# Row appends two steps apart on the sync engine, row loads eight steps ahead, first expert tiles sixteen steps later, in a one-core graph and mixture-of-experts kernel

## The chip, the cores and the metric

The kernel runs on one core of a Trainium2 chip. The metric is the device time of one execution in microseconds (us), as the median of several runs. The rows shown here come from one further execution that was taken with the hardware profiler.

## The reference, cut to what matters

A graph layer over 6250 nodes (206,250 sorted edges) is followed by a mixture of eight experts, of which each node takes two.

```python
def _L0_gnn_ref(...):
    msgs = v[src] * edge_weight[:, None]
    agg = jax.ops.segment_sum(msgs, dst, num_segments=v.shape[0])
    h = agg + epsilon * v
    h = jax.nn.relu(_layer_norm(h @ w1.T + b1, g1, beta1))
    h = jax.nn.relu(_layer_norm(h @ w2.T + b2, g2, beta2))
    return h

def _L0_ffn_ref(...):
    logits = xt @ Wr + br
    top_p, top_idx = jax.lax.top_k(jax.nn.softmax(logits, axis=-1), TOP_K)
    weights = top_p / top_p.sum(axis=-1, keepdims=True)
    xe = xn[None] * ln_g[:, None, :] + ln_b[:, None, :]
    h = jax.nn.gelu(jnp.einsum('end,edh->enh', xe, W1) + b1[:, None, :], approximate=False)
    y = jnp.einsum('enh,ehd->end', h, W2) + b2[:, None, :]
    ...

x = x + _L0_gnn_ref(_layernorm(x), ...)
x = x + _L0_ffn_ref(_layernorm(x)[None], ...)[0]
```

## The kernel before, in words

**Edges.** The edges are cut into 1612 edge tiles of 128. One edge tile is a *step*. In a step the GpSimd engine (POOL) gathers 128 rows of normed nodes by an indirect DMA (line 562, into a ring of 16 buffers), VectorE (DVE) builds a 128x128 selection (L867), and TensorE (PE) multiplies both into a window sum in PSUM (L631, two matmuls). POOL may run up to 16 gathers ahead of PE: at every fourth step it waits until PE has done step n-12 (L561).

**Nodes.** The 49 node tiles go in 25 pairs (the first is a single tile). A pair starts at its *beat*, a step number; most beats are 64 steps apart. From its beat on, its two graph matmuls, its norms, the router and the choice of experts are spread over some 44 steps on PE, DVE and ScalarE (ACT): L648 and L655 (first product, at the beat and just after), L665 and L673 (second), L681 and L687 (router), L692 to L698 (counts), L707 (its rows sorted by expert, at 40 and 42 steps past the beat). ACT copies the sorted rows out of PSUM (L487).

**Queues of the experts.** For each of the first 23 pairs the sync engine (SP) stores the sorted rows to DRAM (L362), and then *appends* them to the queues of the eight experts, for each node tile and each expert one DMA from DRAM to DRAM (L374) of 128 rows, whose two places it first reads into registers (L372, L373): 16 appends a pair. The first append waits until the stored rows have landed, and the first append of the second node tile waits until the eight of the first have landed, since they overlap in the queue.

**Expert tiles.** Each pair fills about four tiles of 128 rows that are ready for one expert. Tile j has a *turn*, a step at which PE turns its rows (L715); the up products (L727), the gelu (L514) and the down products (L738) come 3 to 11 steps after the turn, DVE takes the output at 13 steps (L1107, L1109), and POOL adds it to the result by an indirect DMA at 27 steps (L587). SP loads a tile's weights (L394) 14 steps before the turn, its rows (L386, tile `x_in`) 6 steps before, its bias (L402) 3 steps after. The row load waits until every append of the tile's pair has landed (L378).

**The order of the work.** Each engine's program is written out in full at build time: `weave` takes, for each engine, the node pairs and expert tiles as generators, which yield the step at which their next piece is due, and writes the pieces in the order of these steps. On PE, DVE and POOL each step itself is also an instruction, so a piece stands behind its step. On SP no step exists: the numbers give only an order, and SP runs through it as fast as its own issue and the semaphores that it waits for allow. In `Plan` the first tile of pair q has its turn at `beat[q] + FIRST_MOE` or later, and tiles are at least 14 steps apart. Three tiles that don't fit before the last edge step are woven around the last pair (`BETWEEN`); the rest stand one after another in a tail (`TAIL`).

Of the kernel before, what the change touches and what calls it, by code (L numbers as in the profile page):

```python
# [22 lines left out]
X_RING = 6  # L23
W_RING = 3
B_RING = 3
FIRST_MOE = 76
LATE_MOE = 62
AMONG = 36
MOE_EVERY = 14
# [44 lines left out]
class Plan:  # L74


    def __init__(self, nodes, edges, experts):
# [33 lines left out]
        for q in range(self.NQ):  # L111
            for k in range(self.new[q]):
                at = max(at + MOE_EVERY, self.beat[q] + (FIRST_MOE if q < self.NS else LATE_MOE))
                self.pair_of.append(q)
# [10 lines left out]
def gnn_moe(nc, x, src_cols, dst_cols, next_dst_cols, weight_cols, epsilon,  # L125
# [19 lines left out]
    with ExitStack() as ctx:  # L145
# [22 lines left out]
        at = 0  # L168
# [13 lines left out]
        at = 0  # L182
# [9 lines left out]
        at = 0  # L192
# [88 lines left out]
        def tiled(view):  # L281
            return view.rearrange("p (t d) -> p t d", d=D)

        def tile_rows(dram, t, n):
            return dram[t * P:(t + n) * P, :].rearrange("(t p) d -> p t d", p=P)
# [8 lines left out]
        def _(sp):  # L294
# [38 lines left out]
            def pair(q):  # L333
                tiles, at = plan.pairs[q], plan.beat[q]
                t, m = tiles[0], len(tiles)
                yield at - 2
                if q:
                    sp.wait_ge(s_x1_stored, 16 * q)
                    sp.wait_ge(s_y, q)
                sp.dma_start(x_tile[:, 0:m, :], tile_rows(x, t, m)).then_inc(s_xg, 16)  # L340
                if t + AGG < NT:
                    yield at + 3
                    n = min(m, NT - (t + AGG))
                    s = (t + 1) % AGG
                    sp.wait_ge(s_h0t, q + 1)
                    sp.dma_start(tiled(agg[:, s * D:(s + n) * D]), tile_rows(base, t + AGG, n)).then_inc(s_base[s // 2], 16)
                yield at + 25
                sp.wait_ge(s_x1, q + 1)
                sp.dma_start(tile_rows(out, t, m), x_tile[:, 0:m, :]).then_inc(s_x1_stored, 16)
                if q == 0:  # L350
                    yield at + 27
                    sp.wait_ge(s_ring, 1)
                    for i in range(2):
                        sp.dma_start(stage[i][2 * P:3 * P, :], pad[:, :]).then_inc(s_tail_clear, 16)
                    sp.dma_start(queue[E * CAP:E * CAP + P, :], pad[:, :]).then_inc(s_pad_rows, 16)
                if q < NS:
                    for i in range(m):
                        yield at + 42 + 2 * i
                        sp.wait_ge(s_copied, tiles[i] + 1)
                        if q:  # L360
                            sp.wait_ge(s_appended, 16 * E * tiles[0])
                        sp.dma_start(stage[i][0:2 * P, :].rearrange("(b p) n -> p b n", p=P), rows[:, i, 1, :, :]).then_inc(s_staged, 16)  # L362
                    for i in range(m):
                        for e in range(E):
                            yield at + 47 + (10 * i + 1.25 * e)
                            if e == 0:
                                sp.wait_ge(s_staged, 16 * (tiles[-1] + 1))
                                sp.wait_ge(s_tail_clear, 32)
                                if tiles[i]:
                                    sp.wait_ge(s_appended, 16 * E * tiles[i])  # L370
                            k = i * E + e
                            source = sp.value_load(at_stage[0:1, k:k + 1], min_val=0, max_val=2 * P)  # L372
                            n = sp.value_load(at_queue[0:1, k:k + 1], min_val=0, max_val=E * CAP)  # L373
                            sp.dma_start(queue[bass.ds(n, P), :], stage[i][bass.ds(source, P), :]).then_inc(s_appended, 16)  # L374

            def load_rows(j):
                q = plan.pair_of[j]
                sp.wait_ge(s_appended, 16 * E * plan.sorted_upto[min(q, NS - 1) + 1])  # L378
                for n in range(NS, q + 1):
                    sp.wait_ge(s_sent[n % 2], 16 * ROUTED * len(plan.pairs[n]))  # L380
                if q >= MAYBE_FROM:
                    sp.wait_ge(s_pad_rows, 16 if q < NQ - 1 else 16 * (E + 1))
                if j >= X_RING:
                    sp.wait_ge(s_added, 16 * (j - X_RING + 1))
                at = sp.value_load(row_list[0:1, j:j + 1], min_val=0, max_val=E * CAP)
                sp.dma_start(x_in[:, j % X_RING, :], queue[bass.ds(at, P), :]).then_inc(s_xin[j % X_RING], 16)  # L386

            def load_weights(j):
                sp.wait_ge(s_list, plan.pair_of[j] + 1)
                e = sp.value_load(expert_list[0:1, j:j + 1], min_val=0, max_val=E - 1)  # L390
                if j >= W_RING:
                    sp.wait_ge(s_f1, 2 * (j - W_RING + 1))
                r = j % W_RING
                sp.dma_start(w1_now[:, r * DC * FF:(r + 1) * DC * FF].rearrange("p (c n) -> p c n", c=DC),  # L394
                             expert_w1[bass.ds(e, 1), :, :].rearrange("e (c p) n -> p (e c) n", p=P)).then_inc(s_w1[r], 16)

            def load_bias(j):
                r = j % B_RING
                e = sp.value_load(expert_list[0:1, j:j + 1], min_val=0, max_val=E - 1)
                if j >= B_RING:  # L400
                    sp.wait_ge(s_ys, j - B_RING + 1)
                sp.dma_start(bias[:, r, :], expert_b2[bass.ds(e, 1), :].to_broadcast([P, D])).then_inc(s_bias[r], 16)  # L402

            def tile_loads(j):
                at = plan.spots[j].turn
                yield at - 14
                if j == 0:
                    sp.wait_ge(s_tables, 1)
                load_weights(j)
                yield at - 6  # L410
                load_rows(j)
                yield at + 3
                load_bias(j)

            weave([pair(q) for q in range(NQ)] + [tile_loads(j) for j in range(plan.SURE)], lambda n: None, ET)
            for j in range(plan.SURE, SLOTS):
                more = sp.alloc_register(f"more_sp{j}")
# [768 lines left out]
```

## Time and profile before

| what | us |
|---|---|
| median of 3 runs | 2532.1 (2525.58 to 2534.15) |
| the profiled execution | 2535.7 |
| its span, first to last instruction | 2533.9 |
| PE busy | 1998.2 (79%) |
| POOL busy | 1718.9 (68%) |
| DVE busy | 1281.4 (51%) |
| ACT busy | 662.2 (26%) |

Busy time does not count the instructions that issue DMAs on SP, nor its register loads. In the rows, an engine's idle time is the gap ahead of an instruction, put down to what released it; "issue" means that nothing in the profile held it. SPq is SP's own queue of instructions, PEld the weight load of PE. The edge steps run from 54.6 us (first gather) to 2310.2 us (last gather); the rest of the last pairs and the tail of expert tiles follow.

### The profile page before, as it was taken

The numbers are of one execution on the slowest core, as the hardware profiler recorded it, in microseconds if no ns is written. First come the engines' busy times: TensorE is split into PE (matmuls) and PEld (weight loads), VectorE is DVE, ScalarE is ACT, GpSimd is POOL, SyncE is SP. The second block draws the span as 40 slices with busy tenths as digits, with TensorE's granted clock in tenths as the row PEclk, the third lists the DMA queues.
The fourth block names the chain that finished last, engine by engine and source line by source line (L and its number), as shares of the span: only waits on it lengthen the run. The fifth ranks groups of instructions, "written<-read, shape, count | busy, mean of one in ns | idle before, by whom it ended". The sixth has DMA issues, their size and how long they took to land.

```text
span 2533.9 us, 40927 instructions
## 1 busy us (share of the span) xinstructions
PE 1998.2 (79%) x9926; PEld 1606.4 (63%) x9926; DVE 1281.4 (51%) x4835; ACT 662.2 (26%) x1586; POOL 1718.9 (68%) x1728
## 2 busy tenths in 40 slices
PE   0778768788779779778779779788779798787697
PEld 0345436577668667657568658567667677666686
DVE  6355445465456546536446446445546366454311
ACT  4101102123223223213223213323313223222442
POOL 1777777777777777777777777676777777774111
PEclk9677879899999989889899889889989898998799
DMA  9954554666666666674666666675775766665363
GB/s 306 316 153 125 158 163 140 196 195 206 205 190 193 208 196 174 210 213 133 205 187 183 208 195 184 189 208 161 206 205 173 207 179 205 198 189 157 115 191 101
DMA packets 225484, 476.88 MB, mean 188 GB/s; under 512 B 42336, under 2 KB 140256, under 8 KB 219488
## 3 DMA queue, kind: packets, MB, share of 16 engines
q0 software_dynamic: 92592, 225.96, 33.3%
q1 hardware_dynamic: 131504, 247.16, 29.9%
q8 instruction: 92, 1.51, 0.2%
q14 instruction: 144, 1.18, 0.1%
q10 hardware_dynamic: 1152, 1.07, 0.1%
HBM read 426.62 MB, written 95.33 MB: 206 GB/s over the span
## 4 chain that ended last, share of the span: by engine, by line
PE 28%; SPq 22%; DVE 15%; DMA 15%; issue 12%; POOL 4%; ACT 2%; ACTq 1%; DVEq 1%; POOLq 0%
SPq L374 8%; PE up L727 7%; PE window L631 7%; SPq L372 6%; SPq L373 6%; DMA expert_queues<-sorted_rows 5%; PE down_bank L738 5%; POOL gathered L562 4%; PE node L673 3%; DMA sorted_rows<-rows 3%; DVE select L867 3%; DMA gathered<-normed_nodes,src_sb 3%; DMA x_in<-expert_queues 2%; PE node L707 1%; DVE n_stats L917 1%
## 5 line engine op out<-in xcount | busy, mean ns | idle before, releaser
L562 POOL DMA_INDIRECT gathered<-normed_nodes,src_sb x1612 | 1545.1, 958 | 591.7 <-issue 497.7
L631 PE MATMUL window<-gathered,select 128*128 128x256 f32 x3224 | 972.2, 423 | 197.5 <-DMA gathered<-normed_nodes,src_sb 135.0
L867 DVE TENSOR_SCALAR select<-const,rel_sb,wgt_sb 128x128 f32<-128x128 f32 x1612 | 534.1, 365 | 883.7 <-PE window L631 844.4
L631 PEld LDWEIGHTS window<-gathered,select 128*128 128x128 f32 x3224 | 614.6, 208 | 429.5 <-issue 232.3
L727 PEld LDWEIGHTS up<-xt,w_now 128*128 128x128 f32 x3296 | 413.1, 200 | 54.0 <-ACT xt L503 44.6
L727 PE MATMUL up<-xt,w_now 128*128 128x128 f32 x3296 | 422.9, 285 | 28.9 <-ACT xt L503 28.9
L738 PE MATMUL down_bank<-w_all,hid_t 128*128 x1648 | 394.2, 383 | 12.7 <-ACT hid_t L514 11.5
L738 PEld LDWEIGHTS down_bank<-w_all,hid_t 128*128 128x128 f32 x1648 | 310.5, 191 | 63.7 <-issue 24.3
L514 ACT ACTIVATE hid_t<-up,small 128x128 f32<-128x128 f32 x824 | 233.3, 370 | 257.1 <-PE up L727 252.9
L587 POOL DMA_INDIRECT out<-y_sb,goes_to x103 | 165.5, 1607 | 197.5 <-DVE y_sb L1109 171.9
L503 ACT ACTIVATE xt<-xt_bank,small 128x128 f32<-128x128 f32 x206 | 83.1, 453 | 510.6 <-issue 444.3
L715 PE MATMUL xt_bank<-const,x_in 128*128 128x128 f32 x206 | 46.6, 313 | 195.2 <-DMA x_in<-expert_queues 195.2
L715 PEld LDWEIGHTS xt_bank<-const,x_in 128*128 128x128 f32 x206 | 28.6, 156 | 211.2 <-DMA x_in<-expert_queues 203.0
L1107 DVE TENSOR_TENSOR y_sb<-down_bank,bias 128x256 f32<-128x256 f32 x103 | 43.7, 425 | 195.1 <-PE down_bank L738 117.0
L447 ACT ACTIVATE n_rstd<-n_moments,const 128x2 f32<-128x2 f32 (+1 forms) x100 | 29.5, 295 | 381.9 <-DVE n_moments L920 347.3
L673 PE MATMUL node<-w_sb,act1t 128*128 128x256 f32 x392 | 107.5, 401 | 0.0
L655 PE MATMUL node<-w_sb,h0t 128*128 128x512 f32 x196 | 104.9, 621 | 0.2 <-ACT h0t L453 0.2
L514 ACT ACT_TABLE_LOAD x53 | 68.0, 1283 | 121.1 <-PE up L727 111.4
L673 PEld LDWEIGHTS node<-w_sb,act1t 128*128 128x128 f32 x392 | 81.0, 207 | 13.1
L487 ACT COPY rows<-node 128x260 f32<-128x260 f32 x90 | 29.4, 379 | 188.7 <-PE node L707 186.6
L461 ACT ACTIVATE act1t<-node,small 128x256 f32<-128x256 f32 (+1 forms) x100 | 49.5, 559 | 83.8 <-PE node L665 81.0
L453 ACT COPY h0t<-node 128x512 f32<-128x512 f32 (+1 forms) x25 | 14.4, 577 | 215.0 <-PE node L648 215.0
(162 smaller groups left out, 1356.3 us busy)
## 6 DMA issues: line engine op xcount, KB each, us to landing
w_now<-expert_w SPq DMA_DIRECT2D x103, 1024.0 KB
expert_queues<-sorted_rows SPq DMA_DIRECT2D x360, 130.0 KB
gathered<-normed_nodes,src_sb POOLq DMA_INDIRECT x1612
x_in<-expert_queues SPq DMA_DIRECT2D x103, 130.0 KB, 4.2
bias<-expert_b SPq DMA_DIRECT2D x103, 128.0 KB, 5.1
sorted_rows<-rows SPq DMA_DIRECT2D x45, 260.0 KB, 3.4
w_all<-expert_w SPq DMA_DIRECT2D x8, 1024.0 KB, 16.7
w_all<-x SPq DMA_DIRECT2D x7, 896.0 KB, 11.8
```

Of the source, the lines that this page charges most:

```text
L372: source = sp.value_load(at_stage[0:1, k:k + 1], min_val=0, max_val=2 * P)
L373: n = sp.value_load(at_queue[0:1, k:k + 1], min_val=0, max_val=E * CAP)
L374: sp.dma_start(queue[bass.ds(n, P), :], stage[i][bass.ds(source, P), :]).then_inc(s_appended, 16)
L514: ins = nc.scalar.activation(hid_t[:, j % 2, at * P:(at + 1) * P], up_bank[half][:, n * P:(n + 1) * P], ACT.Gelu, bias=up_bias_col[:, bass ...
L562: pool.indirect_dma_start(gathered[:, n % RING, :], None, x_scratch, bass.IndirectOffsetOnAxis(ap=src_sb[:, n:n + 1], axis=0)).then_inc(s_ ...
L587: pool.indirect_dma_start(out, bass.IndirectOffsetOnAxis(ap=goes_to[:, j % X_RING:j % X_RING + 1], axis=0), y_sb[:, j % 2, :], None, compu ...
L631: nc.tensor.matmul(window[i % 2][:, 0:D], select[:, n % SELS, :], gathered[:, n % RING, :], start=(n % WINDOW == 0), stop=(n + 1 == edge_s ...
L655: ins = nc.tensor.matmul(node[1 - i][:, 0:HID], h0t[:, (i * DC + c) * P:(i * DC + c + 1) * P], w1_sb[:, c * HID:(c + 1) * HID], start=(c = ...
L673: ins = nc.tensor.matmul(node[0][:, i * D:(i + 1) * D], act1t[:, (c * m + i) * P:(c * m + i + 1) * P], w2_sb[:, c * D:(c + 1) * D], start= ...
L727: ins = nc.tensor.matmul(up_bank[half][:, n * P:(n + 1) * P], w1_now[:, of:of + P], xt[:, j % 2, c * P:(c + 1) * P], start=(c == 0), stop= ...
L738: ins = nc.tensor.matmul(down_bank[:, 0:D], hid_t[:, j % 2, c * P:(c + 1) * P], w, start=(c == 0), stop=(c == FC - 1))
L867: dve.tensor_scalar(select[:, n % SELS, :], iota, rel_sb[:, n:n + 1], wgt_sb[:, n:n + 1], ALU.is_equal, ALU.mult).then_inc(s_select, 1)
```

## The change

Three numbers of the order are changed. `FIRST_MOE` goes from 76 to 92: a pair's first expert tile has its turn 16 steps later, and with it all tiles that follow. On SP the appends are due two steps apart (1.25 before), those of the second node tile 16 steps after those of the first (10 before). The row load is due 8 steps before the turn (6 before).

```diff
-FIRST_MOE = 76
+FIRST_MOE = 92
...
                     for i in range(m):
                         for e in range(E):
-                            yield at + 47 + (10 * i + 1.25 * e)
+                            yield at + 47 + (16 * i + 2 * e)
                             if e == 0:
                                 sp.wait_ge(s_staged, 16 * (tiles[-1] + 1))
...
                 load_weights(j)
-                yield at - 6
+                yield at - 8
                 load_rows(j)
```

On SP, where the appends of pair 7 end (the second node tile's; L372 and L373 read the two places, L374 issues an append, L346 loads own terms for the next pair, L385 and L386 load an expert tile's rows). Before:

```order
L373 ISA x2
L374 ISA
L374 DMA expert_queues<-sorted_rows 16x2080
L346 DMA agg<-own_terms 128x2x256
L385 TENSOR_LOAD row_list
L385 ISA x2
L386 ISA
L386 DMA x_in<-expert_queues 128x260
```

And now, at the same load of own terms:

```order
L374 DMA expert_queues<-sorted_rows 16x2080
L346 DMA agg<-own_terms 128x2x256
L372 TENSOR_LOAD at_stage
L372 ISA x2
L373 TENSOR_LOAD at_queue
L373 ISA x2
L374 ISA
L374 DMA expert_queues<-sorted_rows 16x2080
```

L346 waits for the first instruction of the next pair on PE (L648). Before, all 16 appends stood ahead of it and the row load of the pair's first expert tile right behind; now five of the 16 appends stand behind it, with one bias load and one weight load, and the row load behind all of these.

On PE, at the turn (L715) of pair 7's first expert tile. Before it stands among the second product of the next pair (L665, L673):

```order
L665 MATMUL node<-const,hidden 128x128 x4
L715 MATMUL xt_bank<-const,x_in 128x128 x2
L631 MATMUL window<-gathered,select 128x256 x3
L673 MATMUL node<-w_sb,act1t 128x256 x2
L727 MATMUL up<-xt,w_now 128x128 x8
```

And now behind the router's turn (L681):

```order
L681 MATMUL node<-const,normed 128x128 x4
L631 MATMUL window<-gathered,select 128x256 x2
L715 MATMUL xt_bank<-const,x_in 128x128 x2
L631 MATMUL window<-gathered,select 128x256
L687 MATMUL node<-small,yt 128x8 x4
L631 MATMUL window<-gathered,select 128x256 x2
L727 MATMUL up<-xt,w_now 128x128 x8
```

The turn has moved by 16 steps (16 window sums, L631, with their gathers).

On POOL, where the edge steps end (L562 gathers, L587 adds the outputs of expert tiles, L577 sends the rows of the last two pairs). Before:

```order
L562 DMA gathered<-normed_nodes,src_sb 128x256 x22
L587 DMA out<-y_sb,goes_to 6400x256
L562 DMA gathered<-normed_nodes,src_sb 128x256
L577 DMA expert_queues<-rows,slot 51328x260 x4
L587 DMA out<-y_sb,goes_to 6400x256 x3
L577 DMA expert_queues<-rows,slot 51328x260 x4
L587 DMA out<-y_sb,goes_to 6400x256 x17
```

And now:

```order
L587 DMA out<-y_sb,goes_to 6400x256
L562 DMA gathered<-normed_nodes,src_sb 128x256 x7
L577 DMA expert_queues<-rows,slot 51328x260 x4
L587 DMA out<-y_sb,goes_to 6400x256 x3
L577 DMA expert_queues<-rows,slot 51328x260 x4
L587 DMA out<-y_sb,goes_to 6400x256 x18
```

One add has left the edge steps, and the tail holds one more.

## Rows read from the trace of the kernel before

**Rows 1.** The page: span, then busy time and share of each engine.

```profile
span 2533.9 us, 40927 instructions
PE 1998.2 (79%) x9926; PEld 1606.4 (63%) x9926; DVE 1281.4 (51%) x4835; ACT 662.2 (26%) x1586; POOL 1718.9 (68%) x1728
```

**Rows 2.** Waits of PE, whole span: us in total, times, longest us.

```profile
PE xt_bank L715 <- DMA x_in<-expert_queues: 195.2, 26, 12.5
PE window L631 <- DMA gathered<-normed_nodes,src_sb: 135.0, 186, 4.0
```

**Rows 3.** Chain that ended last, 1260 to 1370 us: start, duration, what.

```profile
1321.06 4.34 DMA expert_queues<-sorted_rows
...
1326.14 2.32 DMA x_in<-expert_queues
1328.51 0.69 PE xt_bank L715 x2
```

**Rows 4.** Timeline of SP, 1260 to 1370 us: start, duration, instructions merged.

```profile
1307.20 6.36 SPq L374 DMA_DIRECT2D expert_queues<-sorted_rows  x4
...
1321.66 0.58 SPq L346 DMA_DIRECT2D agg<-own_terms  x1
1326.14 0.35 SPq L386 DMA_DIRECT2D x_in<-expert_queues  x1
1327.27 0.37 SPq L394 DMA_DIRECT2D w_now<-expert_w  x1
1328.40 0.34 SPq L402 DMA_DIRECT2D bias<-expert_b  x1
```

**Rows 5.** Timeline of PE, 1270 to 1332 us; in brackets the idle time before.

```profile
1276.60 1.04 PE L707 MATMUL node<-rows,hidden 128*128 128x260 f32 x4
...
1328.51 0.69 PE L715 MATMUL xt_bank<-const,x_in 128*128 128x128 f32 x2 [9.10 <-DMA x_in<-expert_queues]
```

**Rows 6.** Waits of POOL in the edge steps, 54 to 2312 us.

```profile
POOL gathered L562 <- issue: 497.7, 1459, 53.5
POOL gathered L562 <- PE window L631: 94.0, 153, 4.6
POOL out L587 <- issue: 21.0, 69, 0.3
POOL out L587 <- DVE y_sb L1109: 17.7, 14, 1.7
```

**Rows 7.** Timeline of POOL, 1260 to 1370 us.

```profile
1281.43 1.62 POOL L587 DMA_INDIRECT out<-y_sb,goes_to  x1 [1.66 <-DVE y_sb L1109]
...
1300.90 1.61 POOL L587 DMA_INDIRECT out<-y_sb,goes_to  x1 [0.30 <-issue]
...
1342.27 0.94 POOL L562 DMA_INDIRECT gathered<-normed_nodes,src_sb  x1 [1.38 <-PE window L631]
```

**Rows 8.** Waits of POOL, then of PE, 54 to 700 us.

```profile
POOL gathered L562 <- PE window L631: 13.7, 45, 0.3
PE xt_bank L715 <- DMA x_in<-expert_queues: 15.4, 4, 8.4
```

**Rows 9.** Waits of POOL, 1590 to 1900 us.

```profile
POOL gathered L562 <- PE window L631: 28.5, 19, 3.6
```

**Rows 10.** Waits of POOL, 2286 to 2312 us.

```profile
POOL gathered L562 <- PE window L631: 3.4, 3, 1.9
```

**Rows 11.** Timeline of PE around the last edge steps.

```profile
2286.02 0.69 PE L715 MATMUL xt_bank<-const,x_in 128*128 128x128 f32 x2 [9.53 <-DMA x_in<-expert_queues]
...
2324.58 1.46 PE L631 MATMUL window<-gathered,select 128*128 128x256 f32 x6
```

**Rows 12.** Chain that ended last, whole span: two neighbouring expert tiles of the tail.

```profile
2426.42 3.80 PE up L727 x32
2433.90 3.80 PE up L727 x32
```

**Rows 13.** Waits of SP, whole span: the load of own terms.

```profile
SPq L346 <- PE node L648: 29.5, 5, 8.9
```

## The prediction

> **What bounds the kernel now.** I read the page first. PE is busy for 79% of the span and POOL for 68% [rows 1], so neither looks full, and the question is what stops them. The waits of PE come next: the largest is 195.2 us at L715, in 26 pieces, for the rows of an expert tile [rows 2]. The chain that ended last shows what stands ahead of such a wait in the pair around 1300 us: the last append needs 4.34 us to land, then the row load is issued and lands in 2.32 us, then PE starts at 1328.51 [rows 3]. PE had been idle for 9.10 us by then [rows 5]. In SP's timeline four appends take 6.36 us, the last one 0.55 us of it, so one starts every 1.94 us; 16 of them keep SP for 31 us a pair [rows 4]. PE had handed over the sorted rows at L707 at 1276.60, so the way from there over the store, the appends and the row load to PE was 51.9 us, and PE had work for 42.8 us of it [rows 5].
>
> What a PE stall is worth is another question, and POOL answers it. Its gathers stand back to back: a gather of 0.94 us and a gap of 0.30 us, again and again, and an add of 1.61 us with the same gap [rows 7]. Nothing in the profile ends that gap ("issue", 0.3 us each) [rows 6]. So POOL has a floor of 1.24 us for a step and 1.91 us for an add, whatever PE does, and with the ring of 16 it goes on gathering through most of a PE stall. Only what POOL itself waits beyond 0.30 us moves the edge steps. That is 94.0 us in 153 waits for PE, less 153 x 0.30, or 48.1 us, and 17.7 us in 14 waits of an add for DVE's output, less 14 x 0.30, or 13.5 us: **61.6 us** in all [rows 6]. Until 700 us PE stalled at L715 for 15.4 us, and POOL's 45 waits were all at 0.3 us: stalls of that size cost nothing at all [rows 8].
>
> **The change part by part.**
>
> *The spacing of the appends.* No append is added or removed. SP knows no steps, so "two apart" delays nothing by itself; it sets what is issued between the appends. Eight appends, one row load, one weight load and one bias load of older expert tiles stand ahead of the row load of the pair's fourth older tile, and five appends now stand behind the load of own terms (L346). That load waits for PE to begin the next pair; in 25 pairs SP waited there only five times, 29.5 us in all [rows 13].
>
> *The first tile 16 steps later.* PE gets 16 more steps of work before L715. At POOL's floor these last at least 16 x 1.24 + 1.91 = 21.7 us, so PE has 42.8 + 21.7 = 64.5 us to cover. On SP's side the way of 51.9 us grows by the loads of one more older tile that now go ahead: three loads, 1.13 us each (1326.14 to 1327.27 to 1328.40) [rows 4], 3.4 us, and by whatever SP waits at L346. That gives 55.3 us against 64.5: **9 us to spare**, and the stall of some 9 us a pair goes. Row loads eight steps ahead instead of six add two steps, 2.5 us, to the margin of the other tiles.
>
> *What is late next.* The fourth older tile's rows stand behind the first eight appends. From L707 these need the store and its landing, 8 x 1.94 us and four loads, an estimate of some 30 us from the same rows, and PE reaches that turn 28 steps after L707, at POOL's floor in 28 x 1.24 + 1.91 = 36.6 us, but sooner where it is catching up with the gathers. I expect small stalls of 0 to 4 us there, of the size that was free before 700 us [rows 8]. After that PE waits for gathers, that is, POOL is the bound.
>
> *The sum, against the profiled execution's 2535.7 us.*
> - POOL's waits up to 2286 us: 61.6 less the part behind the last stall. That part is 3.4 us in 3 waits less 0.9, or 2.5 us [rows 10]. Gain 59.1.
> - The last stall, 9.53 us at 2286.02, stands in the end time whole, since PE does not catch up before its last step at 2324.58 [rows 11]. Gain 9.5.
> - All tiles move by 16 steps, so one add leaves POOL's edge steps: gain 1.9.
> - One more expert tile stands in the tail, where PE has nothing beside it: 2433.90 - 2426.42 = 7.5 us [rows 12]. Loss 7.5. With 16 steps this cannot be less, whatever the rest does.
> - What stays of POOL's waits is not shown by the trace of before. Its bounds: 0, as in the first 700 us, where PE's stalls were short [rows 8], and 31 us, half of today's, if every pair keeps a stall that fills the ring. The nearest place where several tiles of a pair wait for rows instead of one is 1590 to 1900 us, with 28.5 - 19 x 0.30 = 22.8 us of POOL's waits [rows 9]; I leave a quarter of that, 6 us, nearer to the lower end because the margin above is 9 us.
>
> 59.1 + 9.5 + 1.9 - 7.5 - 6 = 57 us less, 2478.7 us. The profiled execution is 3.6 us above the median of the runs (2532.1); against the median I say **2475 us**.
>
> **The rivals.**
>
> *A: half stays.* The stall moves from the first tile to the others, whose loads now stand between appends, and POOL still waits for half of 61.6 us. For it: in the trace it happened between 1590 and 1900 us [rows 9]. Against it: one append (1.94 us) is shorter than two steps (2.5 us), so SP does not fall behind on the way. 31 us less than the sum with nothing left over: 2535.7 - 63 + 31 = 2504, 2500 against the median.
>
> *B: slower.* The wait at L346 takes the place of the one removed. Five appends, 9.7 us, stand behind it, then a landing of 4.34 us, two more loads and the row load with its 2.32 us [rows 3, 4]: some 20 us after PE begins the next pair. The stall comes back whole if PE runs the 28 steps from there to the turn in less than 20 us, less 9. Its floor is 28 x 1.24 = 34.7 us if it has caught up with POOL. So this decides only if L346 itself is held far longer than today's longest, 8.9 us [rows 13]. Then POOL's waits stay and the tail's tile is paid for: 2535.7 + 7.5 = 2543, 2540 against the median, 0.3% slower; a wait of 15 us more a pair would add to that.
>
> *C: all of PE's stall comes back.* If the gaps on POOL could close when PE asks sooner, PE would be the bound and the whole 195.2 us would go: 2535.7 - 195.2 + 7.5 = 2348. Against it: 1459 gaps with nothing to wait for, and the same 0.30 us in POOL's fullest stretches [rows 6, 7]. The Trainium skill (Perfetto Trace Analysis, Identifying the Most-Contended Engine) says that for GpSimd the share of busy time is a fair measure of how near the engine is to its limit. By that rule POOL's 68% would leave a third of the span free, and this rival would hold. The trace does not agree: 0.30 us of every 1.24 us is idle there and is not to be had.
>
> *D: the change does not do what it says.* If the rows are late for a reason other than the appends, the turn 16 steps later gives PE no more than a longer wait. The chain speaks against it: each of its links from the store to L715 is one of SP's or a DMA [rows 3]. The time would be that of B without more, 2540.
>
> **How the numbers follow.** A measurement of this kernel can tell about 0.3%, or 7.6 us, from no change. I give the forecast 0.79, A 0.12, B and D together 0.06, C 0.02, and 0.01 to anything else. The forecast and A and C are faster by far more than 7.6 us; of A's lower part I put 0.03 within 0.3%, where several stalls would eat up the gain. B and D lie at +0.3%, so half of them goes to each side, and the 0.01 to the slow side: faster 0.79 + 0.09 + 0.02 = 0.90, same 0.03 + 0.03 = 0.06, slower 0.03 + 0.01 = 0.04. The range: the lower end takes nothing left of POOL's waits (6 us) and PE some 8 us nearer to the gathers at the end than 9.5 us says, and 3 us for the runs: 2458. The upper end takes in A, 2500, and 5 us for the runs: 2505.
>
> **What would show it.** Right: in the profile of the changed kernel PE's waits at L715 for `x_in` fall from 195 us to below 50, with none above 5 us; POOL's waits for PE and DVE beyond 0.30 us fall to below 15 us; PE's waits for gathers grow; the tail from the last gather to the end holds one more tile of 7.5 us but is not longer than before. Wrong: SP waits at L346 for more than 100 us in all and `x_in` still arrives late (B); or `x_in` waits spread over all four tiles and POOL's waits stay near 30 us (A); or gaps on POOL below 0.30 us (C).

## The result and the profile after

The changed kernel took 2460.8 us in the median of 4 runs (2457.4 to 2466.9), the kernel before 2532.3 us, by now in 4 runs too: ratio 0.9725, 95% interval 0.9698 to 0.9752. On two other chips, as a measure for experiments, it gave 0.9753 (0.9724 to 0.9782) and 0.9783 (0.9760 to 0.9806). The forecast was 2475 us, 14 us too high; the measured time lies inside its range, near the lower end (2458). The profiled execution took 2466.9 us, the slowest of the four; between the two profiled executions lie 68.8 us, where the sum said 57.

The page of the changed kernel, span and busy time, then the chain that ended last by line:

```profile
span 2465.0 us, 40920 instructions
PE 2030.5 (82%) x9926; PEld 1614.8 (66%) x9926; DVE 1299.3 (53%) x4835; ACT 652.1 (26%) x1579; POOL 1715.8 (70%) x1728
...
PE 32%; POOL 18%; DMA 12%; issue 8%; DVE 5%; SPq 1%; ACT 1%; ACTq 1%; DVEq 0%; POOLq 0%
POOL gathered L562 16%; DMA gathered<-normed_nodes,src_sb 11%; PE window L631 9%; PE up L727 8%; PE down_bank L738 8%; PE node L655 2%; POOL out L587 2%; PE node L673 1%; DVE select L867 1%; DVE n_stats L917 1%; PE node L707 1%; PE node L687 1%; PE node L665 0%; DMA sorted_rows<-rows 0%; DMA out<-y_sb,goes_to 0%
```

For comparison, the same line by engine of the kernel before:

```profile
PE 28%; SPq 22%; DVE 15%; DMA 15%; issue 12%; POOL 4%; ACT 2%; ACTq 1%; DVEq 1%; POOLq 0%
```

PE still has the largest share of the chain. But POOL has gone from 4% to 18%, its gathers are now the line with the largest share, and SP's queue has fallen from 22% to 1%. Waits of POOL in the edge steps of the changed kernel (54 to 2255 us), which answer to [rows 6]:

```profile
POOL gathered L562 <- issue: 503.4, 1478, 53.5
POOL gathered L562 <- PE window L631: 40.5, 133, 0.3
POOL out L587 <- issue: 25.0, 82, 0.3
```

133 x 0.30 is 39.9 us, so beyond its gaps POOL waits for PE for 0.6 us in all, and no add waits for DVE any more. Before, the same reading gave 61.6 us. Waits of PE in the same stretch, against [rows 2]:

```profile
PE window L631 <- DMA gathered<-normed_nodes,src_sb: 252.7, 240, 43.6
...
PE node L681 <- DVE normed L927: 45.3, 18, 5.7
...
PE xt_bank L715 <- DMA x_in<-expert_queues: 4.6, 5, 1.5
```

The wait for rows of expert tiles has gone from 195.2 us to 4.6, and PE waits for gathers instead (its longest, 43.6 us, is the start of the edge steps; before, a wait of that length stood under DVE's selection, so without it the waits for gathers went from 135.0 to 209.1 us). One pair of the changed kernel, SP (1240 to 1345 us) and then PE, against [rows 4, 5]:

```profile
1256.89 0.38 SPq L394 DMA_DIRECT2D w_now<-expert_w  x1
1257.62 0.39 SPq L362 DMA_DIRECT2D sorted_rows<-rows  x1
...
1267.97 0.58 SPq L374 DMA_DIRECT2D expert_queues<-sorted_rows  x1
1269.40 0.35 SPq L386 DMA_DIRECT2D x_in<-expert_queues  x1
1271.16 6.33 SPq L374 DMA_DIRECT2D expert_queues<-sorted_rows  x4
...
1280.40 2.54 SPq L374 DMA_DIRECT2D expert_queues<-sorted_rows  x2
...
1285.46 0.57 SPq L374 DMA_DIRECT2D expert_queues<-sorted_rows  x1
...
1287.50 0.33 SPq L386 DMA_DIRECT2D x_in<-expert_queues  x1
1290.94 4.41 SPq L374 DMA_DIRECT2D expert_queues<-sorted_rows  x3
1295.39 0.58 SPq L346 DMA_DIRECT2D agg<-own_terms  x1
...
1310.90 0.34 SPq L386 DMA_DIRECT2D x_in<-expert_queues  x1
```

```profile
1255.76 1.15 PE L707 MATMUL node<-rows,hidden 128*128 128x260 f32 x4
...
1271.67 0.44 PE L715 MATMUL xt_bank<-const,x_in 128*128 128x128 f32 x2 [0.79 <-DMA x_in<-expert_queues]
...
1292.00 0.38 PE L715 MATMUL xt_bank<-const,x_in 128*128 128x128 f32 x2
1320.24 0.38 PE L715 MATMUL xt_bank<-const,x_in 128*128 128x128 f32 x2
```

The third row load (1310.90) is that of the pair's first expert tile, whose turn on PE is 1320.24, without a wait. The load at 1287.50 is that of the fourth older tile; it stands behind eight appends, and its turn at 1292.00 also starts without a wait, but only just: the median landing of `x_in` on the page is 3.9 us. The one wait for rows in this pair, 0.79 us at 1271.67, is that of the third older tile, whose load (1269.40) stands behind the first append. SP hardly waits at L346 (whole span, against [rows 13]); the wait for the stored sorted rows to land has grown. The changed kernel, then the kernel before:

```profile
SPq L372 <- DMA sorted_rows<-rows: 123.4, 23, 8.1
...
SPq L346 <- PE node L648: 22.3, 6, 11.1
```

```profile
SPq L372 <- DMA sorted_rows<-rows: 86.2, 23, 6.0
```

The end, from POOL's last gather on (POOL, then PE), of the changed kernel and then of the kernel before:

```profile
2244.22 0.95 POOL L562 DMA_INDIRECT gathered<-normed_nodes,src_sb  x1 [0.30 <-issue]
```

```profile
2257.86 1.12 PE L648 MATMUL node<-const,agg 128*128 128x128 f32 x4 [3.70 <-DVEq L902]
...
2316.60 6.48 PE L727 MATMUL up<-xt,w_now 128*128 128x128 f32 x32 [7.97 <-ACT xt L503]
```

```profile
2310.15 0.99 POOL L562 DMA_INDIRECT gathered<-normed_nodes,src_sb  x1 [0.30 <-issue]
```

```profile
2332.40 1.12 PE L648 MATMUL node<-const,agg 128*128 128x128 f32 x4 [6.36 <-DVEq L902]
...
2393.49 6.32 PE L727 MATMUL up<-xt,w_now 128*128 128x128 f32 x32 [11.21 <-ACT xt L503]
```

The last gather has moved from 2310.15 to 2244.22 us, 65.9 us earlier. From there to the end of the span it was 223.8 us and is 220.8, although a tile of some 7.5 us [rows 12] has been added.

### The profile page after: what moved, and what is told of

Same layout as the page of the kernel before. It is cut to its first block, busy times and chain, and to the rows that moved or that the text cites. A ratio compares the mean times of both kernels' runs of the same rounds, so it can differ in the third digit from the quotient of the medians.

```text
span 2465.0 us, 40920 instructions
## 1 busy us (share of the span) xinstructions
PE 2030.5 (82%) x9926; PEld 1614.8 (66%) x9926; DVE 1299.3 (53%) x4835; ACT 652.1 (26%) x1579; POOL 1715.8 (70%) x1728
## 4 chain that ended last, share of the span: by engine, by line
PE 32%; POOL 18%; DMA 12%; issue 8%; DVE 5%; SPq 1%; ACT 1%; ACTq 1%; DVEq 0%; POOLq 0%
POOL gathered L562 16%; DMA gathered<-normed_nodes,src_sb 11%; PE window L631 9%; PE up L727 8%; PE down_bank L738 8%; PE node L655 2%; POOL out L587 2%; PE node L673 1%; DVE select L867 1%; DVE n_stats L917 1%; PE node L707 1%; PE node L687 1%; PE node L665 0%; DMA sorted_rows<-rows 0%; DMA out<-y_sb,goes_to 0%
## 5 line engine op out<-in xcount | busy, mean ns | idle before, releaser
L562 POOL DMA_INDIRECT gathered<-normed_nodes,src_sb x1612 | 1542.8, 957 | 544.3 <-issue 503.4
L631 PE MATMUL window<-gathered,select 128*128 128x256 f32 x3224 | 993.7, 425 | 288.6 <-DMA gathered<-normed_nodes,src_sb 252.7
L867 DVE TENSOR_SCALAR select<-const,rel_sb,wgt_sb 128x128 f32<-128x128 f32 x1612 | 546.8, 365 | 871.5 <-PE window L631 825.5
L631 PEld LDWEIGHTS window<-gathered,select 128*128 128x128 f32 x3224 | 603.8, 208 | 540.1 <-issue 303.1
L727 PEld LDWEIGHTS up<-xt,w_now 128*128 128x128 f32 x3296 | 424.7, 206 | 62.0 <-ACT xt L503 52.6
L727 PE MATMUL up<-xt,w_now 128*128 128x128 f32 x3296 | 436.6, 291 | 30.9 <-ACT xt L503 30.6
L738 PE MATMUL down_bank<-w_all,hid_t 128*128 x1648 | 401.5, 388 | 9.1 <-ACT hid_t L514 5.3
L587 POOL DMA_INDIRECT out<-y_sb,goes_to x103 | 164.8, 1600 | 185.6 <-DVE y_sb L1109 156.3
L447 ACT ACTIVATE n_rstd<-n_moments,const 128x2 f32<-128x2 f32 (+1 forms) x100 | 29.5, 295 | 383.7 <-DVE n_moments L920 352.7
L673 PE MATMUL node<-w_sb,act1t 128*128 128x256 f32 x392 | 101.9, 384 | 0.0
L673 PEld LDWEIGHTS node<-w_sb,act1t 128*128 128x128 f32 x392 | 76.2, 195 | 10.5
L681 PE MATMUL node<-const,normed 128*128 128x128 f32 x98 | 21.8, 361 | 49.3 <-DVE normed L927 49.3
L447 ACT ACT_TABLE_LOAD x48 | 61.6, 1283 | 0.9
```

The lines of the kernel that those rows point to most:

```text
L447: nc.scalar.activation(n_rstd[:, 0:m], n_moments[:, 1:2 * m:2], ACT.Sqrt, bias=ln_eps).then_inc(s_dev, 1)
L562: pool.indirect_dma_start(gathered[:, n % RING, :], None, x_scratch, bass.IndirectOffsetOnAxis(ap=src_sb[:, n:n + 1], axis=0)).then_inc(s_ ...
L587: pool.indirect_dma_start(out, bass.IndirectOffsetOnAxis(ap=goes_to[:, j % X_RING:j % X_RING + 1], axis=0), y_sb[:, j % 2, :], None, compu ...
L631: nc.tensor.matmul(window[i % 2][:, 0:D], select[:, n % SELS, :], gathered[:, n % RING, :], start=(n % WINDOW == 0), stop=(n + 1 == edge_s ...
L673: ins = nc.tensor.matmul(node[0][:, i * D:(i + 1) * D], act1t[:, (c * m + i) * P:(c * m + i + 1) * P], w2_sb[:, c * D:(c + 1) * D], start= ...
L727: ins = nc.tensor.matmul(up_bank[half][:, n * P:(n + 1) * P], w1_now[:, of:of + P], xt[:, j % 2, c * P:(c + 1) * P], start=(c == 0), stop= ...
```

## The experiments

The theory after the result: the time of a pair was set by SP's way from the sorted rows over 16 appends to the first expert tile, and by PE's work after it, in turn; the change lengthens the work that PE has meanwhile, so POOL's gathers become the bound. Rivals: the spacing of the appends is what helps; the row loads two steps earlier are; POOL was the bound all the time; the ring of 16 gathers was too short. In the kernels with an added line, line numbers behind that line are higher by one than before.

**1. The first tile alone.**

```diff
-FIRST_MOE = 76
+FIRST_MOE = 92
```

> The kernel before with the first tile 16 steps later and nothing else. Theory (what counts is SP's way of some 52 us from the sorted rows to the first tile against the time that PE has work for, now some 64 us): nearly all of the gain is there, 2455 to 2475 us, PE's waits for x_in below 60 us in all. Rival (the spacing of the appends is needed, since loads of older tiles come late behind a bunch of 16 appends): 2490 us or more, with x_in waits of 80 us or more spread over several tiles of each pair.

Measured: 2552.8 us against 2524.2, ratio 1.0121 (1.0099 to 1.0144): slower. The theory failed here and the rival held. Waits of PE, then of POOL, 54 to 2330 us, of this kernel:

```profile
PE xt_bank L715 <- DMA x_in<-expert_queues: 210.7, 34, 11.3
```

```profile
POOL gathered L562 <- PE window L631: 108.4, 130, 4.0
POOL out L587 <- DVE y_sb L1109: 22.1, 23, 2.2
```

Its SP and PE timelines around one pair show which tiles wait:

```profile
1293.78 0.39 SPq L362 DMA_DIRECT2D sorted_rows<-rows  x1
...
1303.65 4.47 SPq L374 DMA_DIRECT2D expert_queues<-sorted_rows  x3
...
1308.96 0.36 SPq L386 DMA_DIRECT2D x_in<-expert_queues  x1
...
1336.08 0.34 SPq L386 DMA_DIRECT2D x_in<-expert_queues  x1
```

```profile
1291.92 1.14 PE L707 MATMUL node<-rows,hidden 128*128 128x260 f32 x4
...
1311.57 0.69 PE L715 MATMUL xt_bank<-const,x_in 128*128 128x128 f32 x2 [4.03 <-DMA x_in<-expert_queues]
...
1338.82 0.69 PE L715 MATMUL xt_bank<-const,x_in 128*128 128x128 f32 x2 [7.26 <-DMA x_in<-expert_queues]
...
1369.94 0.63 PE L715 MATMUL xt_bank<-const,x_in 128*128 128x128 f32 x2
```

The first tile (1369.94) no longer waits. The two older tiles before it do: with the turns 16 steps later, the older tiles' row loads fall among the appends, and the second of them, issued at 1336.08, stands behind 14 of the 16. The price fits: POOL's waits beyond 0.30 us are 108.4 - 39.0 + 22.1 - 6.9 = 84.6 us, 23.0 more than before. Less the add of 1.9 us that is 21.1 us, and the last gather came 21.6 us later than in the kernel before, at 2331.78. With the tail's tile of 7.5 us it makes 28.6 us. That the medians differ by just 28.6 is luck in the last digit, since the runs of this kernel alone spread over 11 us.

**2. The row loads six steps ahead.**

```diff
-                yield at - 8
+                yield at - 6
```

> The changed kernel with the row loads six steps ahead again. Theory: the two steps only add to a margin that is there, so the time stays within 5 us of the changed kernel's 2461. Rival (the fourth older tile's rows, behind eight appends, need the two steps): x_in waits of 40 us or more and 10 us or more slower.

Measured: 2463.2 us, ratio 0.9761 (0.9745 to 0.9777); on other chips the changed kernel gave 0.9725 to 0.9783. PE's waits for `x_in`, 54 to 2300 us:

```profile
PE xt_bank L715 <- DMA x_in<-expert_queues: 16.9, 17, 2.1
```

There are now 17 short waits of about 1 us, 11 of the third older tile and 6 of the fourth, and POOL's waits are still nil. The two steps are margin, as the theory said, and nearly all the margin that these older tiles have. Runs 1 and 2 were on the same chip and differ in the spacing alone: with the first tile 16 steps later, it is worth 2552.8 - 2463.2 = 89.6 us.

**3. Fewer and more steps.** In the changed kernel:

```diff
-FIRST_MOE = 92
+FIRST_MOE = 87    (or 106)
```

> The changed kernel with the first tile 11 steps later than before instead of 16, so that the tail holds as many tiles as before. Theory: the margin of 9 us shrinks by 5 x 1.25 = 6 us and is still positive, POOL stays the bound, and the tail's tile of 7.5 us is saved against one add of 1.9 us: 5.6 us less, about 2455. Rival (all 16 steps are needed): x_in stalls of several us in each pair come back, POOL waits again, 2470 or more.

> The changed kernel with the first tile 14 steps later still, one more tile in the tail. Theory (POOL has nothing left to wait for, so later tiles gain nothing): 7.5 - 1.9 = 5.6 us more, about 2466. Rival (there are stalls left that a larger margin removes): 2455 or less.

Measured on the same chip as 2: 2463.1 us with 87 (ratio 0.9766, 0.9750 to 0.9783) and 2470.2 us with 106 (0.9787, 0.9769 to 0.9804). With 87, PE waited for `x_in` for 8.3 us and POOL beyond its gaps for 2.0, so 11 steps are enough; but the 5.6 us expected for the saved tile did not show. The timelines show why at least in part. With 87 the last gather came at 2245.19 us and PE's first instruction of the last pair (L648) at 2259.30, against 2242.56 and 2254.99 in run 2: a tile whose turn is at step 1608 of 1612 does its work after the last step all the same. With 106 the time was 6.9 us above that of run 2, where 5.6 were expected: later tiles only cost the tail.

**4. Close appends, but early row loads.** The kernel before with `FIRST_MOE = 92` and

```diff
             def load_rows(j):
                 q = plan.pair_of[j]
+                sp.wait_ge(s_list, q + 1)
...
-                yield at - 6
+                yield at - 24
```

> The first tile 16 steps later, the appends close together as before, but all row loads 24 steps ahead, so that the older tiles' row loads stand ahead of the 16 appends on SP (and a wait for the tile list ahead of the row load, which now comes before the weights). Theory (the spacing works only because it lets the older tiles' row loads past; SP needs no gaps): within 8 us of the changed kernel, x_in waits below 40 us. Rival (the bunch of 16 appends itself does the harm, by its traffic or by holding SP): 25 us or more slower than the changed kernel, as the first-tile edit alone was.

The changed kernel on the same chip, for comparison:

> The changed kernel itself once more, as the measure for the others on the same chip: 2.4 to 2.9% less than the kernel before.

Measured: 2466.6 us against 2465.6 for the changed kernel, ratios 0.9755 (0.9726 to 0.9785) and 0.9753. PE's waits for `x_in` were 6.5 us, in a single wait. So the appends may stand as close as before; what counts is that the older tiles' row loads do not stand behind most of them. The spacing in the change is one way to do that: it lets those loads in between the appends, and it works by order alone.

**5. Less work for POOL.** In the changed kernel and in the kernel before, without every 16th gather from the second round of the ring on, 99 of 1612. PE then multiplies older rows in their place, so the results are not the reference's:

```diff
-                pool.indirect_dma_start(gathered[:, n % RING, :], None, x_scratch, ...
+                if n < RING or n % RING != RING - 1:
+                    pool.indirect_dma_start(gathered[:, n % RING, :], None, x_scratch, ...
...
-                pe.wait_ge(s_gather[n % RING], 16 * (n // RING + 1))
+                pe.wait_ge(s_gather[n % RING], 16 * (n // RING + 1 if n % RING != RING - 1 else 1))
```

> The changed kernel without the gather of every 16th edge tile from the second ring round on (99 of 1612; their products use the rows of the tile 16 steps before at the earliest, so the sums are not the reference's). Theory (POOL is the bound of the edge steps): 99 x 1.25 = 124 us less work on POOL, of which 80 us or more show in the time. Rival (PE and the pair's chain are the bound as much): less than 40 us.

> The same 99 gathers left out of the kernel before. Theory (from the first expert tile on, SP's appends and PE in turn set the pace, 90 us a pair, and POOL only waits): 15 x 1.25 = 19 us from the steps ahead of the first tile and little more, 15 to 45 us less. Rival (POOL was the bound before too, beside the stalls): 80 us or more less, as in the changed kernel.

Measured: the changed kernel fell to 2353.7 us, 112 us less than it took on the same chip; the kernel before stayed at 2526.8 us against 2527.5 (ratio 0.9997, 0.9977 to 1.0017). With the other sums the router filled one more expert tile (208 matmuls at the turn, two a tile, instead of 206), which costs both a tile. The last gather tells it without the tail; in the changed kernel and in the kernel before, both with 99 gathers left out:

```profile
2125.39 0.95 POOL L563 DMA_INDIRECT gathered<-normed_nodes,src_sb  x1 [0.30 <-issue]
```

```profile
2293.53 0.99 POOL L563 DMA_INDIRECT gathered<-normed_nodes,src_sb  x1 [0.30 <-issue]
```

Against the same kernel with all gathers it came earlier by 118.8 of 124 us in the one and by 16.6 in the other. Where the rest went in the kernel before, its POOL waits say (54 to 2330 us, against [rows 6]):

```profile
POOL gathered L563 <- PE window L632: 183.4, 180, 6.9
POOL out L588 <- DVE y_sb L1110: 40.6, 18, 2.9
```

That is 183.4 - 54.0 + 40.6 - 5.4 = 164.6 us beyond the gaps, 103 us more than the 61.6 before: POOL merely waited longer. The rival (POOL the bound before too) is out, and POOL is the bound now.

**6. A deeper ring.** In the kernel before:

```diff
-RING = 16
+RING = 20
-X_RING = 6
+X_RING = 3
-EVEN = Spots(0, 1, 3, 5, 5, 7, 8, 11, 13, 27)
+EVEN = Spots(0, 1, 3, 5, 5, 7, 8, 11, 13, 31)
```

> The kernel before with a ring of 20 gathers instead of 16, adds four steps later to match, and three buffers for rows of expert tiles instead of six to make room. Theory (POOL's waits for PE only show that SP's appends and PE in turn are slower; a deeper ring fills up as well): within 10 us of the kernel before, PE's x_in waits still near 200 us. Rival (the ring is what turns PE's stalls into POOL's waits, and four gathers, 5 us, cover most of the 2.8 us that POOL waits a pair): 30 us or more less.

Measured: 2558.4 us, ratio 1.0153 (1.0127 to 1.0180). Neither forecast came true, and this run doesn't settle the matter. The last gather came at 2280.62 us, 29.5 us earlier than in the kernel before, and PE's waits for `x_in` were 153.2 us, not near 200; so the edge steps did gain about what the rival said, and more than the theory allows. The tail then lost more than that, since with three buffers SP had to wait for adds before it could load rows (its waits, whole span; all 16 come after the last gather):

```profile
SPq L384 <- DMA out<-y_sb,goes_to: 113.1, 16, 11.4
```

Three things were changed at once, and which of them moved the edge steps stays open.

**7. How many steps it takes.** As in 4, with `FIRST_MOE = 84` and row loads 16 steps ahead, and with 80 and 12:

> The appends close together as before, the first tile 8 steps later than before and all row loads 16 steps ahead, so that the older tiles' rows stand ahead of the appends; the tail is as long as before. Theory: PE has 42.8 + 8 x 1.25 = 52.8 us of work for a way that is some 2 us shorter than 51.9 us without the older tile's row load in it, so no stall is left: the ratio of the changed kernel (0.973 to 0.975) or up to 0.002 below. Rival (the way needs the 16 steps): x_in waits above 80 us, ratio above 0.985.

> The same with the first tile only 4 steps later and row loads 12 steps ahead. Theory: PE has 47.8 us for a way of some 50 us, so a stall of 2 to 4 us stays in each pair, 40 to 90 us of x_in waits, which POOL's ring covers: ratio 0.973 to 0.982. Rival (any stall in a pair costs as it did before): ratio above 0.985.

> The changed kernel again, as the measure for the two before it on the same chip: ratio 0.972 to 0.976.

Measured: 2460.2 us with 84 (ratio 0.9764, 0.9740 to 0.9789), 2463.1 with 80 (0.9769, 0.9745 to 0.9794), 2467.8 for the changed kernel (0.9783, 0.9760 to 0.9806). PE's waits for `x_in`, 54 to 2330 us, with 84 and with 80:

```profile
PE xt_bank L716 <- DMA x_in<-expert_queues: 8.1, 1, 8.1
```

```profile
PE xt_bank L716 <- DMA x_in<-expert_queues: 32.9, 8, 6.6
```

Four steps leave 32.9 us of waits, fewer than the 40 to 90 expected: 8, not one a pair, all at the first tile. They cost POOL 1.8 us in all (127 waits for PE, 39.9 us). Eight steps leave one wait. Both versions have a median below the changed kernel's, by 7.6 and 4.7 us, but the intervals overlap: they are not told apart from it. No run left the first tile at 76 with the older tiles' loads early or the appends apart, so whether it has to move at all stays open.

## Why the prediction was right, and where it was not

- *A PE stall is worth what POOL waits beyond its gap.* Right in size: of 61.6 us 0.6 are left, and the last gather moved by 65.9 us: 61.0, the add of 1.9, and 2.3 that the gathers themselves took less (1545.1 to 1542.8 us busy) make 65.2. Run 5 adds what the row could not tell: POOL's waits were not a sign that POOL was nearly the bound. They only say how far another could be sped up before POOL would be.
- *What stays of POOL's waits.* This term was mis-sized: 6 us allowed, 0.6 measured. PE's small stalls, as in the first 700 us [rows 8], cost nothing. It is the largest part, 5.4 us, of the nearly 12 us by which the sum fell short; 2.5 are waits behind the last stall that it left standing, 2.3 the gathers, 1.0 the end, and 0.7 stay unexplained.
- *The end.* The sum had PE 9.5 us earlier and the tail 7.5 us longer. From the last gather to L648 it was 22.3 us and is 13.6, or 8.6 less, close to the term. The tail's first tile waited for ACT 7.97 us, where the trace of before has 11.21; this was not foreseen, and no run tried it. These two and the tile make 8.6 + 3.2 - 7.5 = 4.3 us less; 3.0 were measured.
- *The first tile 16 steps later.* PE's time came out as said, 64.5 us (1255.76 to 1320.24). SP's way was longer than the 55.3 us worked out: the row load is issued 55.1 us after L707 and with 3.9 us to land makes 59.0, so some 5.4 us were to spare, not 9. What was longer is the store of the sorted rows: SP's first append came 10.35 us after the second store (1257.62 to 1267.97), before 6.29 us:

```profile
1278.36 0.39 SPq L362 DMA_DIRECT2D sorted_rows<-rows  x1
1284.65 0.57 SPq L374 DMA_DIRECT2D expert_queues<-sorted_rows  x1
```

  Its last half sentence, that the stall goes, holds for the first tile only. Run 1 shows that this edit alone makes the kernel slower: the stall moves to the older tiles, as rival A had it, and costs POOL 23 us more than before.
- *The spacing, "what is late next".* That it works by order alone was right (run 4). The older tile's rows were put at some 30 us against 36.6; measured were 31.7 to the issue and about 35.6 landed, against 36.2. The third older tile was overlooked; it is at least as tight (0.79 us of wait in this pair, 11 of the 17 waits of run 2). So the spacing, which has no term of its own in the sum, decides whether the later first tile gains or loses (runs 1 and 2). What it would gain alone no run shows.
- *The rivals.* A: of 61.6 us of POOL's waits not half is left but 0.6; it held for the first tile's edit alone (run 1). D: the rows do come in time with the turns and loads in another order. B: SP waited at L346 for 22.3 us in all, less than before. C: no gap before a gather fell below 0.30 us. The Trainium skill (Perfetto Trace Analysis, Identifying the Most-Contended Engine) takes the busy share of GpSimd for a fair measure of how near it is to its limit. Here the measurement decides otherwise: at 70% busy POOL was the bound, since taking 124 us of gathers and gaps from it made the edge steps 118.8 us shorter (run 5).

## What to carry to other kernels

Price a stall by the waits of the engine that would be the next bound, less the gap that its instructions have anyway in the trace; this gives what can be won before that engine becomes the bound, not who sets the pace now. To learn who does, take work from an engine and see whether the time or only its waits change. And when a consumer is moved away from a late producer on an in-order queue, list every other load that now falls behind that producer: the stall can move to one of them, as it did in run 1.

## What was not expected of the hardware

The sorted rows' store took longer to land in the changed kernel: SP's waits for it went from 86.2 to 123.4 us over 23 pairs, 1.6 us each. In the pair shown a weight load of 1 MB is now issued at 1256.89, between the two stores. That is so in 14 pairs of the changed kernel, and there the first append came 9.0 to 11.1 us after the second store (mean 10.0). In its two pairs with a bias load in that place it was 6.4 and 6.6 us, and in the 14 such pairs of the kernel before 5.6 to 7.9 (mean 6.5). In run 3 with 87, where 14 pairs have a row load there, it was 3.9 to 5.1 us, and SP's waits fell to 61.6 us. So the delay goes with the weight load from pair to pair. No run moved that load alone, so that it is the cause is likely, not shown.
